# Feed-forward stage of a two-layer transformer kernel: earlier place of two store issues, and sixteen identity products ahead of the last transposes

### What does this kernel compute?

```python
x = _layernorm(x + _L0_attn_ref(x, ...))       # gives x1
x = _layernorm(x + _L0_ffn_ref(x, ...))        # gives x2, the "second norm"
x = _layernorm(x + _L1_attn_ref(x, ...))       # its first product is x2 @ w_qkv
x = _layernorm(x + _L1_ffn_ref(x, ...))

def _L0_ffn_ref(x, w_gate, w_up, w_down):      # hidden width 768
    gate = jnp.einsum('bsd,hd->bsh', x, wg)
    up = jnp.einsum('bsd,hd->bsh', x, wu)
    h = jax.nn.silu(gate) * up
    return jnp.einsum('bsh,dh->bsd', h, wd)
```

### What was edited?

ScalarE's step ended with: square root of the first norm, high halves of x1, square root of the second norm, store of the values, store of the query and key halves. Now the two stores are issued right behind the first norm's square root, ahead of the high halves of x1 and the second norm's square root. And in the last step TensorE computes sixteen 128x128 products of the identity with itself, into a bank that nobody reads, before it waits for the last block's x2. No other engine's program changes.

```diff
+        LAST_FILLS = 16
@@ TensorE
             def turn_x2(b, h):
                 if now := lagged(b, h, 2):
                     n, i, new = now
+                    if n == BLOCKS - 1:
+
+                        pe.wait_ge(S["lo_done"], BLOCKS * 4)
+                        for _ in range(LAST_FILLS):
+                            pe.matmul(PG[0][:, 0:P], ident, ident, start=True, stop=True)
                     pe.wait_ge(S["x2_done"], (n + 1) * TPK)
@@ ScalarE
                 if now := lagged(b, h, 0):
                     n, i, new = now
                     deviation(0, i, n, "aggr1", "std1")
-                    high_halves(n, x1T, PG, "x1")
-                if now := lagged(b, h, 1):
-                    n, i, new = now
-                    deviation(1, i, n, "aggr2", "std2")
                 if now := lagged(b, h, 2):
                     n, i, new = now
                     tok = slice(n * BLK, (n + 1) * BLK)
@@
                         act.wait_ge(S["lo_done"], (n + 1) * 4 + 4)
                         act.dma_start(d["qk1"][:, :, tok].rearrange("a p n -> p a n"),
                                       halves[:].rearrange("p s k n -> p (s k) n")).then_inc(halves_out, 16)
+                if now := lagged(b, h, 0):
+                    high_halves(now[0], x1T, PG, "x1")
+                if now := lagged(b, h, 1):
+                    n, i, new = now
+                    deviation(1, i, n, "aggr2", "std2")
```

### What does the profiler show before the change?

How to read it: one execution, slowest core, us unless ns; L and a number is a source line. 1 busy time by engine, 2 the same in 40 slices (tenths; PEclk the granted TensorE clock), 3 DMA queues, 4 the chain that set the end, 5 groups by cost and what they waited for, 6 DMA issues and landing times. The chain is left out here.

```text
span 1920.6 us, 34540 instructions
## 1 busy us (share of the span) xinstructions
PE 1801.7 (94%) x12658; PEld 1172.6 (61%) x12658; DVE 1429.7 (74%) x2814; ACT 1116.8 (58%) x2212; POOL 531.4 (28%) x686
## 2 busy tenths in 40 slices
PE   8989999999999999799999979999999986999995
PEld 4545444444444444488888855556555565999994
DVE  7879999999999999266677655566666544766665
ACT  4645888888888888623232214455364632655555
POOL 5750000333000001142223112212525243444444
PEclk9976999999999999899999978998999998999997
DMA  4883744564334502123354255545566334655555
GB/s 168 286 251 52 123 84 90 135 147 116 82 57 81 85 18 82 34 61 110 110 169 160 88 191 125 144 100 134 154 152 155 89 98 141 154 156 146 142 113 197
DMA packets 146598, 239.16 MB, mean 125 GB/s; under 512 B 25829, under 2 KB 81158, under 8 KB 146448
## 3 DMA queue, kind: packets, MB, share of 16 engines
q1 hardware_dynamic: 113312, 171.48, 36.4%
q0 software_dynamic: 17024, 34.25, 6.8%
q10 hardware_dynamic: 16112, 31.46, 4.6%
HBM read 137.49 MB, written 96.60 MB: 122 GB/s over the span
## 5 line engine op out<-in xcount | busy, mean ns | idle before, releaser
L994 DVE TENSOR_REDUCE b_mx<-b_PM 128x1 f32<-128x512 f32 x1024 | 621.3, 679 | 19.4 <-PE b_PM L848 19.0
L970 ACT ACTIVATE b_probs<-b_PS 128x512 f32<-128x512 f32 x1000 | 523.9, 606 | 70.4 <-PE b_PS L902 55.1
L848 PE MATMUL b_PM<-b_kst,b_qst 48*128 48x512 f32 x888 | 281.4, 431 | 0.0
L2912 ACT ACTIVATE d_probs<-d_PS 128x512 f32<-128x512 f32 (+3 forms) x384 | 166.4, 496 | 191.4 <-PE d_PS L2815 190.8
L902 PE MATMUL b_PS<-b_qst,b_kst 50*128 50x512 f32 x744 | 256.8, 436 | 3.2 <-issue 1.2
L2951 DVE TENSOR_REDUCE d_mx<-d_PM 128x2 f32<-128x1024 f32 (+1 forms) x192 | 179.8, 950 | 102.4 <-PE d_PM L2767 57.4
L902 PEld LDWEIGHTS b_PS<-b_qst,b_kst 50*128 50x128 f32 x744 | 120.5, 184 | 164.2 <-ACT b_probs L970 147.4
L2867 POOL TENSOR_SCALAR_AFFINE_SELECT d_probs<-d_probs 128x128 f32<-128x128 f32 x256 | 75.2, 307 | 273.9 <-ACT d_probs L2912 269.2
L790 POOL CAST b_mhalves<-b_maxima 128x16 fp32r<-128x16 f32 x32 | 6.3, 197 | 505.6 <-DVE b_maxima L1003 505.6
L848 PEld LDWEIGHTS b_PM<-b_kst,b_qst 48*128 48x128 f32 x888 | 142.1, 185 | 5.2
L874 PE MATMUL b_PO<-b_probs,x_v 128*32 128x384 f32 (+2 forms) x2048 | 145.2, 390 | 0.0
(11 more groups left out here) (316 smaller groups left out, 3739.0 us busy)
## 6 DMA issues: line engine op xcount, KB each, us to landing
halves<-a_parts SPq DMA_DIRECT2D x7, 2048.0 KB, 8.7
qk<-c_halves ACTq DMA_DIRECT2D x7, 2048.0 KB
w_w<-L_ffn_fc1T SPq DMA_DIRECT2D x12, 1024.0 KB, 5.0
w_w<-L_ffn_fc2T SPq DMA_DIRECT2D x12, 1024.0 KB, 6.3
b_qst<-halves SPq DMA_DIRECT2D x72, 128.0 KB, 4.4
b_kst<-halves SPq DMA_DIRECT2D x72, 128.0 KB, 7.5
d_qst<-qk SPq DMA_DIRECT2D x36, 256.0 KB, 5.0
d_kst<-qk SPq DMA_DIRECT2D x36, 256.0 KB, 7.0
```

The costliest lines, as they stand in the source:

```text
L848: mm = pe.matmul(PM[n % MBANKS][:], qst[buf][at, p, first:first + P], kst[buf][at, p, kh * BLK:(kh + 1) * BLK], start=True, stop=True)
L970: act.activation(probs[:, s % RING], score_bank(g, s)[:], ACT.Exp).then_inc(exped, 1)
L994: dve.tensor_reduce(mx[:, half, (r * PAIRS0 + p) * TPH + t, kh:kh + 1], PM[n % MBANKS][:], AX.X, ALU.max)\
L2912: act.activation(probs[:, s % RING, 0:w], PS[bank(s)][:, 0:w], ACT.Exp).then_inc(exped, 1)
```

### How fast was the old version?

| what | before |
|---|---|
| time, median of 3 runs | 1919.41 us (1919.35 to 1925.64) |
| span of the profiled execution | 1920.6 us |
| busy share: TensorE (PE) / VectorE (DVE) / ScalarE (ACT) / GpSimd (POOL) | 94% / 74% / 58% / 28% |
| TensorE idle in the repeated step, ahead of the gate product that waits for `hidden` | 0.62 us (0.52 us in the step without `weigh`) |
| issue of the store of values / of halves on ScalarE's queue | 0.37 to 0.41 us / 0.52 us |
| TensorE idle between the last down product and the last x2 transposes | 4.38 us |

### What was expected?

VectorE's chain was taken to bound the repeated step, TensorE's half clock and VectorE's store wait the stage's end. Terms 0.5 + 2.07 + 0.3 + 0.3 gave 3.2 us off; forecast 1916.3 us, range 1910.5 to 1920.5.

### What happened to the run time?

New time over old: 0.997, so close to no change.

| | before | after |
|---|---|---|
| time, median of 22 runs | 1918.41 us (1913.87 to 1925.64) | 1912.91 us (1904.31 to 1919.86) |
| ratio after / before | | 0.997, 95% interval 0.9959 to 0.998 |
| span of the profiled execution | 1920.6 us | 1907.4 us |

The kernel became 5.5 us faster (0.3%), inside the forecast range and on the forecast side; 3.2 us were forecast. The two profiled spans differ by 13.2 us, but single executions of the changed kernel lie up to 15.6 us apart, so that difference is no measure of the change. The last two steps of the stage are: their length repeats to about 0.1 us in two traces of the changed kernel.

A forecast was written before the change was run, and what follows sets the result against it.

The forecast's parts named there:

- The identity products fit the gap: Last step, TensorE's 4.38 us idle before the x2 transposes: sixteen products fit if one takes under 0.27 us, holding the clock.
- The rival: Last step: identity products last 0.5 us each, run 3.6 us past the gap, delay the transposes; 1922 us, no separate chance.
- At the full clock, 2.07 us less for the last twelve products for queries and keys and 0.3 us less for the transposes ahead of them: End of stage, TensorE: held clock saves 2.07 us on twelve c_PG products, about 0.3 us on transposes and what follows.
- The rest up to the next stage: End of stage: halves stored some 10 us earlier, so VectorE starts with the products; its removed wait gives about 0.3 us.
- The repeated step gains nothing, the one step without the weighing up to 0.5 us: Repeated step: VectorE's chain ends last, six steps gain nothing; the one without x_att, where VectorE awaited SiLU, up to 0.5 us.
- The second drop stays: Attention behind the stage: the 0.50 clock after an unfilled 3.2 us gap stays; sparing it would bring 5 to 10 us more.

### Why was the prediction right, and where it was short?

The forecast was 1916.3 us, 3.2 us below before; 1912.91 us were measured, 5.5 us below. The direction and the mechanism held. The sum was short, just outside the interval of 3.8 to 7.9 us: the terms that it names are in the traces, with 3.4 us, and some 2 us of the measured gain have no place in it. That the measured time lies in the range although the sum lacks them is in part luck: the range was wide.

- **Main cause, shown.** The gain of the stage needs both halves of the change. TensorE's clock fell to 0.50 after a 4.38 us gap and made twelve products take 5.07 us; and VectorE had to wait 6.09 us for a late store before it could cut their results. With the stores alone moved, the distance from block 6's products to the next stage's first product shrank by 0.38 us (38.15 to 37.77). With the identity products alone it grew by 1.86 us, since TensorE finished early and VectorE waited 8.03 us for the same store; 1.6 of the 1.86 us are a late end of that store, one of whose sixteen shares landed 1.6 us behind the others, just after a fetch of program code on a DMA engine. With both it shrank by 2.72 and 2.64 us. The times agree: 0.9996 and 1.0005 of before for the halves, 0.997 and 0.9974 for the whole.
- **"The identity products fit the gap": right.** The rival had them last 0.5 us each and delay the transposes. Sixteen of them took 3.73 us, 0.233 us each, against a limit of 0.27 us; TensorE then idled 0.81 us, and the clock stayed at 1.00. The Trainium skill, Perfetto Trace Analysis, section Matmul Optimizations, says that the matmul engine scales power by utilization, so that products should run back to back; in this gap the trace agrees, with 3.03 us where it was 5.07 us.
- **At the full clock, 2.07 us less for the last twelve products for queries and keys and 0.3 us less for the transposes ahead of them: right.** The products went from 5.07 to 3.03 us, 2.04 us less; from the start of the transposes to the first of these products it went from 2.93 to 2.66 us, 0.27 us less. The rest up to the next stage, forecast as 0.3 us, was 0.43 us.
- **"The repeated step gains nothing, the one step without the weighing up to 0.5 us": right, with that term too small.** SiLU came earlier, but the hidden product on VectorE starts behind the 1.22 us weighing of the attention sums, before as after, and TensorE's wait of 0.62 us for it stayed in every such step. Only the step without the weighing gained: VectorE's wait for SiLU there went from 0.95 to 0.25 us. That is 0.70 us, in all four kernels with the early stores, and none in the kernel with the identity products alone. The 0.5 us of the sum is no more than TensorE's wait of 0.52 us behind it, which is gone too.
- **"The second drop stays": right, and what it was worth was wrong.** The clock fell to 0.50 again in the attention behind the stage. The prediction priced its removal at 5 to 10 us. With nine more identity products at the border of the two stages the slow stretch was 24 us long in place of 31 us, and a fixed ScalarE copy behind it came only 0.6 to 0.8 us sooner (about 1 us from the next stage's first product on, as that product itself came later), because TensorE waits for VectorE's reductions there. What the removal of all 31 us would bring was not tried.
- **What the sum lacks: open.** The terms that the traces show add up to 3.4 us (2.7 in the last two steps, 0.7 in the step without the weighing). The times say 5.5 us in both sets of runs; in the second, nine runs of the changed kernel, the interval is 2.1 to 7.9 us, which holds 3.4. No later term could be located: over the last 722 to 731 us of the span the six traces scatter by 8 us, with no difference between kernels with and without the change. The mean granted clocks of the single executions point somewhere: 0.9575 over 32 executions before, 0.9598 over 31 of the changed kernel. Over 1915 us that is 8 to 9 us less of half clock each, an estimate, and the slow stretch removed at the end of the stage is only 6.8 of them (1116.3 to 1123.1 us before). So other stretches may have become a little shorter or rarer as well, but 2 us are within the scatter of these clocks, and it was not shown.

### What carries over to other kernels?

When TensorE's clock falls behind a gap, filling the gap pays only if the engine that takes the results can start on them; look for what the consumer waits on at that point (here a store queued behind a square root) and move both: here the early store alone brought 0.4 us at the end of the stage, and the filled gap alone none. Before pricing a half-clock stretch by its length, look at what ends the waits inside it: where TensorE waited for VectorE's reductions, 7 us of full clock returned about 1 us. Where one execution differs from the next by several microseconds, compare distances between fixed instructions around the change, not two spans.

### What was not expected of the hardware?

The clock fell without a long gap ahead of it. With nine more identity products at the border of the stages TensorE was busy 2.39 of the last 4 us at 1.00, with no finished pause over 0.56 us, and 0.50 followed; in the kernels without them the fall at this place came during or behind a gap of 2.76 us or more. And in the kernel before the clock fell at 1307 us, for 13.7 us, with TensorE busy 4.81 of the 5 us from 1300 and 4.81 of the 5 us from 1305 us on.

A fetch of program code can hold up a store. In the kernel with the identity products alone a store of 2 MB landed 12.3 us after its issue, about 10.6 us after it in the kernel before. The bulk moved at some 390 GB/s in both; the difference is one of its sixteen shares, which ended 1.6 us behind the others, right behind a 16 KB packet of code that took a DMA engine for 0.88 us.

The same packets stand beside long issues. The issue of that store on ScalarE's queue took 0.52 us as a rule and 2.27 to 2.58 us seven times in the six traces; each of the seven began within 0.2 us of such a code packet (in the changed kernel at 1101.46 and 1101.53 us). One more issue of this store, just as close to a packet, took 0.52 us, so the packet is not enough by itself. It cost nothing here, because ScalarE was idle.
